# Local attention in a Trainium2 kernel: unpadded P V and scores in four and eight array tiles

## The chip, the cores and the metric

One Trainium2 chip, all 8 cores, one launch. Cores 2b and 2b + 1 both compute batch element b and differ only in which half of the rows they carry through the last two stages. The metric is device microseconds of the slowest core.

Names: TensorE is PE in profile rows, and its weight loads are PEld; VectorE is DVE, ScalarE is ACT, GpSimd is POOL, SyncE is SP.

## The reference

x is (4, 1024, 128). Four layers follow each other, each as x = x + layernorm(layer(layernorm(x))). The second one is what this case is about, with 16 heads of 64, windows of 32 tokens, six times over:

```python
x = attn_layer(shift_tokens(x), Wqkv[i], ...) + x
x = ffn_layer(shift_tokens(x), ...) + x
...
q, k, v = jnp.split(x @ Wqkv, 3, -1)
q, k = l2norm(q) * qs, l2norm(k) * ksc
q = q * cos * scale + rotate_half(q) * sin * scale
k = k * cos / scale + rotate_half(k) * sin / scale
...
# each window of 32 queries sees its own and the preceding 32 keys
sim = jnp.einsum('bhwie,bhwje->bhwij', bq, bk2) * 8.0
sim = jnp.where(mask, -jnp.finfo(sim.dtype).max, sim)
out = jnp.einsum('bhwij,bhwje->bhwie', jax.nn.softmax(sim, -1), bv2)
```

The first layer is a delta-rule recurrence, the third a causal attention, the fourth a mixture of 16 experts.

## The kernel before, in words

The program has four stages. `stage_b` (from line 909) computes the second layer. It works on 48 blocks s of 128 tokens: 6 layers with 8 blocks each (`NJ` = 8, `S` = 48). Two blocks make a feed-forward group f (24 groups).

For one block:

- `qk_proj` and `v_proj` (TensorE, `project`, line 1220): six projections of 512 columns, each as three fp32r matmuls with a split x and W, into the banks PQ0 and PQ1.
- `square` (ScalarE, 1416), `chunk` (VectorE, 1649 and 1652) and `sum_sq` (1660) read a bank; `add` (GpSimd, 1121) and `norm` (1130) finish the rotation and the norm of q and k in SBUF.
- `turn_qk` (TensorE, 1246): 16 transposes into PT0 and PT1. `copy_q` (ScalarE, 1438) writes q into `qTz`, where a 128-row stationary operand holds two heads (head a in rows 64a to 64a + 63) in 64 columns, 32 columns a head, with zeros in the other quarter blocks: two 64-partition copies per bank. `copy_k` (1452, 1453) writes `kT`.
- `scores(s, h)` (TensorE, 1260), h = 0 or 1 for eight heads each: 16 matmuls, stationary `qTz` (128 rows, 64 columns), streaming 64 keys of `kT`. The output takes partitions 0 to 63 or 64 to 127 of PS[h], i alternating: two array tiles of 128 x 64. An fp32 matmul that is not a transpose stands in the trace as two loads and two matmul records.
- `masks` (VectorE, 1708) adds the mask in PSUM, `maxima` (1716) reduces, `shift_out` (1725) subtracts and writes to `Sm` in SBUF, `exps` (ScalarE, 1508), `sums` (1734) and `inverses` (1741) on VectorE, `p_norm` (GpSimd, 1156). Each exists for h = 0 and 1.
- `turn_p` (TensorE, 1272): 8 transposes. `copy_p` (ScalarE, 1519) writes them into the zero-padded `PTz`, again as two 64-partition copies per bank.
- `pv(s, h)` (TensorE, 1290): 16 matmuls, stationary V or VS (V moved by 32 tokens; `shift_v` on SyncE makes it with two DMAs per block), streaming 64 columns of `PTz`; the output alternates between partitions 0 to 63 and 64 to 127 (index a).
- `copy_ot` (ScalarE, 1530), `out_proj` (TensorE, 1304: 8 matmuls into PO0), `residual` (VectorE, 1753).
- For each two blocks the feed-forward layer: `ff_turn`, `ff_back`, `ff_up` (1344), `ff_down` (1355), with `gelu`, `gate` and `ff_residual` around them.

The order on each engine is written out by hand, in a `pair(k)` for each of the four engines that runs two blocks in a software pipeline; k runs over `PAIRS`, and calls for blocks outside 0 to 47 issue nothing. Semaphores order the engines. `take(bank, ...)` makes TensorE wait until the last reader of a PSUM bank is done, before it writes that bank again.

Of the kernel before, what the change touches and what calls it, by code (L numbers as in the profile page):

```python
# [6 lines left out]
ALU = mybir.AluOpType  # L7
ACT = mybir.ActivationFunctionType
AX = mybir.AxisListType
P = 128  # L10
# [892 lines left out]
def stage_b(nc, sem_of, XA, identf, Wqkv, q_scale, k_scale, Wo, ln_g, ln_b, W1, b1, W2, b2, rot_dram, mask_dram, split, front):  # L903
# [31 lines left out]
    with ExitStack() as ctx:  # L935
# [34 lines left out]
        qTz = sb("qTz", [P, NP, 4, 2, WIN])  # L970
# [11 lines left out]
        PTz = sb("PTz", [P, NP, 2, 2, 2, WIN])  # L982
# [23 lines left out]
        scored, masked, max_ready, ps_shifted, exped, p_summed, rinv_ready, p_normed = (  # L1006
            sem("scored"), sem("masked"), sem("max_ready"), sem("ps_shifted"), sem("exped"), sem("p_summed"),
# [14 lines left out]
        PAIRS = range(-8, S // 2 + 11)  # L1022
# [11 lines left out]
        def _(sp):  # L1034
# [34 lines left out]
            sp.wait_ge(zeroed, 8)  # L1069
# [14 lines left out]
        def _(pool):  # L1084
# [51 lines left out]

            def ff_norm(f):
# [21 lines left out]
            def pair(k):  # L1159

                p_norm(2 * k - 10, 1)
                scale_table(2 * k - 7)
                add(2 * k - 8, 3)
                norm(2 * k - 8, 0)
                norm(2 * k - 8, 1)
                add(2 * k - 7, 0)
                norm(2 * k - 8, 2)
                norm(2 * k - 8, 3)
                add(2 * k - 7, 1)
                p_norm(2 * k - 9, 0)  # L1170
                add(2 * k - 7, 2)
                x_low(k - 3)
                add(2 * k - 7, 3)
                scale_table(2 * k - 6)
                p_norm(2 * k - 9, 1)
                norm(2 * k - 7, 0)
                ff_norm(k - 6)
                norm(2 * k - 7, 1)
                w_low(k + 1)
                add(2 * k - 6, 0)  # L1180
                norm(2 * k - 7, 2)
                add(2 * k - 6, 1)
                norm(2 * k - 7, 3)
                add(2 * k - 6, 2)
                p_norm(2 * k - 8, 0)
# [11 lines left out]
            pool.memset(qTz[:, :, :, :, :], 0.0).then_inc(zeroed, 1)  # L1197
# [6 lines left out]
        def _(pe):  # L1204
# [44 lines left out]
            def scores(s, h):  # L1249
# [155 lines left out]
        def _(act):  # L1405
# [12 lines left out]
            def copy_v(s, a):  # L1418
# [4 lines left out]
                if s >= 3:  # L1423
                    act.wait_ge(pv_mm, 2 * s - 4)
# [1153 lines left out]
```

## Time and profile before

| | us |
|---|---|
| median of 3 runs (lowest, highest) | 1126.92 (1124.77, 1132.15) |
| profiled execution, its own time | 1128.81 |
| span of its slowest core, core 0 | 1127.0 |
| spans of all cores | 1112.5 to 1127.0 |

| core 0, whole span | busy us | share |
|---|---|---|
| TensorE matmuls | 900.2 | 80% |
| TensorE weight loads | 760.3 | 67% |
| VectorE | 970.4 | 86% |
| ScalarE | 824.0 | 73% |
| GpSimd | 785.9 | 70% |

`stage_b` runs from about 209 to 1005 us. The shares are means over stages with different limits, so it is the stretch inside that stage that has to be read. Matmul records overlap, and their ends are modelled; a time that the matmuls take of their queue is read from start to start.

### The profile page before, as it was taken

Reading aid. Unit: us, or ns where it says so; the run is one execution under the profiler, and the core shown is the slowest. Engines: PE = TensorE matmul, PEld = TensorE weight load, DVE = VectorE, ACT = ScalarE, POOL = GpSimd, SP = SyncE. Lnnn points to the kernel's source line nnn. Section 1 sums busy time; section 2 is a strip of 40 time slices with the busy share of each in tenths; the row PEclk is TensorE's granted clock in tenths of the full one; section 3 lists DMA queues with packets and bytes.
Section 4 is the critical chain, followed back from the end, with each engine's and each line's share of the span. In section 5 each row is a group of like instructions: output and inputs, shape, how many; then the busy total and the mean of one; then the engine's idle time right before and its main releaser. Section 6 shows DMA issues by size and latency. Waiting matters only on the chain. (4 is left out here: it accounts for less than half of the span.)

```text
span 1127.0 us, 28260 instructions; the slowest of 8 cores (1112.5 to 1127.0 us)
## 1 busy us (share of the span) xinstructions
PE 900.2 (80%) x10175; PEld 760.3 (67%) x10175; DVE 970.4 (86%) x2323; ACT 824.0 (73%) x1716; POOL 785.9 (70%) x763
## 2 busy tenths in 40 slices
PE   3242000289999999999999999999999999966596
PEld 2232000158888888888888888888888888754496
DVE  8988999489999999999999999999999999547634
ACT  4343122369999999999999999999999999744243
POOL 3975545389988888888988888888988887302200
PEclk8556555579999999999999999999999999977699
DMA  2001000341111112121311122021211011014000
GB/s 78 0 1 28 5 5 6 113 103 54 53 38 54 55 53 63 49 58 54 91 54 38 54 79 58 28 58 54 77 39 39 21 40 40 20 27 145 1 1 10
DMA packets 43757, 51.84 MB, mean 46 GB/s; under 512 B 17318, under 2 KB 32228, under 8 KB 43620
## 3 DMA queue, kind: packets, MB, share of 16 engines
q1 hardware_dynamic: 43620, 50.04, 15.9%
q8 instruction: 83, 1.36, 0.5%
q14 instruction: 54, 0.44, 0.1%
HBM read 24.07 MB, written 0.79 MB: 22 GB/s over the span
## 5 line engine op out<-in xcount | busy, mean ns | idle before, releaser
L1121 POOL TENSOR_TENSOR b_qk<-b_qk,b_m 128x512 f32<-128x512 f32 x192 | 247.0, 1287 | 24.3 <-DVE b_m L1652 23.8
L1130 POOL TENSOR_TENSOR b_qk<-b_qk,b_rn 128x512 f32<-128x512 f32 x192 | 199.1, 1049 | 62.8 <-DVE b_rn L1694 62.8
L1649 DVE TENSOR_TENSOR b_qk<-b_PQ,b_tab 128x512 f32<-128x512 f32 x192 | 130.3, 679 | 25.8 <-ACT b_sq L1416 24.5
L1652 DVE TENSOR_TENSOR b_m<-b_PQ,b_tab 128x512 f32<-128x512 f32 x192 | 130.5, 680 | 0.1
L1660 DVE TENSOR_REDUCE b_ss<-b_sq 128x8 f32<-128x512 f32 x192 | 125.7, 675 | 0.9 <-ACT b_sq L1416 0.9
L1416 ACT ACTIVATE b_sq<-b_PQ 128x512 f32<-128x512 f32 x192 | 114.4, 597 | 12.9 <-PE b_PQ L1220 8.7
L1246 PE MATMUL b_PT<-zero_ident,b_qk 128*128 128x128 f32 x768 | 121.4, 281 | 0.9 <-POOL b_qk L1130 0.9
L1156 POOL TENSOR_TENSOR b_Sm<-b_Sm,b_rinv 128x512 f32<-128x512 f32 x96 | 100.4, 1046 | 20.4 <-DVE b_rinv L1741 20.4
L1519 ACT COPY b_PTz<-b_PT 64x512 f32<-64x512 f32 x192 | 111.0, 578 | 4.8 <-PE b_PT L1272 2.8
L1438 ACT COPY b_qTz<-b_PT 64x512 f32<-64x512 f32 x192 | 110.6, 576 | 2.0 <-PE b_PT L1246 0.3
L1260 PEld LDWEIGHTS b_PS<-b_kT,b_qTz 128*64 128x64 f32 x3072 | 96.2, 139 | 18.0 <-issue 16.4
L1260 PE MATMUL b_PS<-b_kT,b_qTz 128*64 128x64 f32 x3072 | 106.2, 225 | 0.6 <-ACT b_kT L1453 0.4
L1246 PEld LDWEIGHTS b_PT<-zero_ident,b_qk 128*128 128x128 f32 x768 | 88.4, 142 | 18.6 <-POOL b_qk L1130 2.0
L1290 PE MATMUL b_PO<-b_PTz,b_VS 128*64 128x64 f32 x1536 | 99.4, 228 | 0.0
L1304 PEld LDWEIGHTS b_PO<-b_OT,b_wo 128*128 128x128 f32 x768 | 93.1, 192 | 3.6 <-ACT b_OT L1530 0.4
L1290 PE MATMUL b_PO<-b_PTz,b_V 128*64 128x64 f32 x1536 | 94.8, 222 | 0.0
L1304 PE MATMUL b_PO<-b_OT,b_wo 128*128 128x128 f32 x768 | 93.6, 275 | 0.1
L1290 PEld LDWEIGHTS b_PO<-b_PTz,b_VS 128*64 128x64 f32 x1536 | 77.5, 137 | 20.7 <-issue 20.5
L1220 PE MATMUL b_PQ<-wh,b_xh 128*128 128x512 f32 x144 | 73.1, 507 | 16.2 <-POOL b_xl L1107 8.5
L1344 PE MATMUL b_PS<-b_xnT,b_w 128*128 128x256 f32 (+1 forms) x288 | 78.4, 398 | 0.7 <-issue 0.7
L1290 PEld LDWEIGHTS b_PO<-b_PTz,b_V 128*64 128x64 f32 x1536 | 78.0, 138 | 0.0
L1220 PE MATMUL b_PQ<-b_wh,b_xh 128*128 128x512 f32 x144 | 71.1, 494 | 0.0
(328 smaller groups left out, 2434.1 us busy)
## 6 DMA issues: line engine op xcount, KB each, us to landing
b_VS<-b_V SPq DMA_DIRECT2D x48, 384.0 KB, 3.5
raw<-in_L_ffn_Wqkv_dram SPq DMA_DIRECT2D x24, 384.0 KB, 5.1
b_VS<-b_V SPq DMA_DIRECT2D x48, 128.0 KB, 3.6
b_wo<-in_L_ffn_Wo_dram SPq DMA_DIRECT2D x6, 512.0 KB
d_w<-in_L_ffn_W_dram SPq DMA_DIRECT2D x2, 1024.0 KB, 9.7
b_w<-in_L_ffn_W_dram SPq DMA_DIRECT2D x6, 341.0 KB
a_X<-in_L_attn_x_dram SPq DMA_DIRECT2D x2, 512.0 KB, 5.4
b_rot<-in_rot_dram SPq DMA_DIRECT2D x1, 768.0 KB, 7.5
```

What stands on the lines that cost most here:

```text
L1121: pool.tensor_tensor(x, x, m2[:, c % 2, :], ALU.add).then_inc(summed, 1)
L1130: pool.tensor_tensor(x, x, rn[:, s % 2, 8 * c:8 * c + 8].unsqueeze(2).broadcast_to([P, 8, DH]), ALU.mult)\
L1220: mm = pe.matmul(bank[:, :], x[:, s // 2 % 2, t0:t0 + P], w[l % 2][:, col:col + 512], start=(n == 0), stop=(n == len(parts) - 1))
L1246: mm = pe.transpose(PT[g % 2][:, p * P:(p + 1) * P], qk[:, s % 2, (4 * g + p) * P:(4 * g + p + 1) * P], identf[:, :])
L1260: mm = pe.matmul(PS[h][HALF * i:HALF * i + HALF, P * p + HALF * u:P * p + HALF * u + HALF], qTz[:, 4 * h + p, w, :, :].rearrange("p a t -> ...
L1290: mm = pe.matmul(out[:, i], v, PTz[:, 4 * h + p, i, a, :, :].rearrange("p u t -> p (u t)"), start=True, stop=True)
L1304: mm = pe.matmul(PO[0][:, 0:P], wo[:, l % 2, p, :], OT[:, p, :], start=(p == 0), stop=(p == NP - 1))
L1416: act.activation(sq[:, c % 2, :], PQ[c % 2][:, :], ACT.Square).then_inc(squared, 1)
L1519: ins = act.copy(PTz[r, 4 * h:4 * h + 4, :, :, u, :].rearrange("p c i a t -> p (c i a) t"), PT[h][r, :].rearrange("p (c t) -> p c t", t=WIN))
L1649: dve.tensor_tensor(qk[:, s % 2, c * 512:(c + 1) * 512].rearrange("p (h d) -> p h d", d=DH), src, ctab, ALU.mult)
L1652: dve.tensor_tensor(m2[:, c % 2, :].rearrange("p (h a d) -> p h a d", a=2, d=DH // 2), swapped, stab, ALU.mult)\
L1660: dve.tensor_reduce(ss[:, 8 * c:8 * c + 8, 0], sq[:, c % 2, :].rearrange("p (h d) -> p h d", d=DH), AX.X, ALU.add)\
```

## The change

Zero padding goes from both attention products. `qT` and `PTu` hold the transposes as they are, in two buffers, each written by one 128-partition copy per bank. `scores(s)` is now one group of 64 matmuls for all 16 heads, each with 64 rows (one head) and 32 stationary columns, streaming 64 keys: eight array tiles of 64 x 32, rows by a, columns by i and b. Even heads go to PS0, odd heads to PS1. `pv(s)` is one group of 64 matmuls with 64 rows (half of the tokens), 64 stationary columns of V or VS and 32 streamed columns: four array tiles of 64 x 64, rows by u, columns by a. The order of the loops is in the diff. For the odd heads (h = 1), `masks` writes to `Sm` in SBUF in place of PSUM, `maxima` reads it there, and a new `shift` on GpSimd subtracts the maximum; for the even heads all stays on VectorE. The two memsets of the padded tiles go (`zeroed` counts to 6 in place of 8). All four orders are written anew, and `PAIRS` begins two later and ends one earlier. The core of the diff; the orders of ScalarE, VectorE and GpSimd are left out, and that of TensorE stands:

```diff
--- before.py
+++ after.py
@@ -967,7 +967,7 @@
-        qTz = sb("qTz", [P, NP, 4, 2, WIN])
+        qT = sb("qT", [P, 2, NP, P])
@@ -979,7 +979,7 @@
-        PTz = sb("PTz", [P, NP, 2, 2, 2, WIN])
+        PTu = sb("PTu", [P, 2, 2, 4, P])
@@ -1003,8 +1003,8 @@
-        scored, masked, max_ready, ps_shifted, exped, p_summed, rinv_ready, p_normed = (
+        scored, masked, max_ready, ps_shifted, sm_shifted, exped, p_summed, rinv_ready, p_normed = (
...
@@ -1019,7 +1019,7 @@
-        PAIRS = range(-8, S // 2 + 11)
+        PAIRS = range(-6, S // 2 + 10)
@@ -1053,7 +1053,7 @@
             def shift_v(s):
-                    sp.wait_ge(pv_mm, 2 * s - 2)
+                    sp.wait_ge(pv_mm, s - 1)
@@ -1134,6 +1134,15 @@
+            def shift(s):
+                if not is_block(s):
+                    return
+                x = half_of(s, 1)
+                pool.wait_ge(max_ready, 2 * s + 2)
+                pool.tensor_tensor(x, x, mx[:, s % 2, 8:16].unsqueeze(2).broadcast_to([P, 8, HALF]), ALU.subtract)\
+                    .then_inc(sm_shifted, 1)
             def ff_norm(f):
@@ -1158,31 +1167,33 @@
             def pair(k):
...
@@ -1194,7 +1205,6 @@
-            pool.memset(qTz[:, :, :, :, :], 0.0).then_inc(zeroed, 1)
@@ -1246,20 +1256,22 @@
-            def scores(s, h):
-                if not is_block(s):
-                    return
-                pe.wait_ge(qk_copied, 4 * s + 3 + h)
-                take(PS[h], ps_shifted, 2 * s + h + 1)
-                for p in range(4):
+            def scores(s):
+                if not is_block(s):
+                    return
+                pe.wait_ge(qk_copied, 4 * s + 4)
+                take(PS[0], ps_shifted, s + 1)
+                take(PS[1], masked, 2 * s + 2)
+                for c in range(4):
-                            w = 2 * u + i
-                            lo = WIN * w
-                            mm = pe.matmul(PS[h][HALF * i:HALF * i + HALF, P * p + HALF * u:P * p + HALF * u + HALF],
-                                           qTz[:, 4 * h + p, w, :, :].rearrange("p a t -> p (a t)"),
-                                           kT[:, 4 * h + p, s % NK, lo:lo + 2 * WIN], start=True, stop=True)
+                            for b in range(2):
+                                for a in range(2):
+                                    r, w, lo = slice(HALF * a, HALF * a + HALF), 2 * u + i, HALF * i + WIN * b
+                                    mm = pe.matmul(PS[a][lo:lo + WIN, P * c + HALF * u:P * c + HALF * u + HALF],
+                                                   qT[r, s % 2, 2 * c + b, WIN * w:WIN * w + WIN],
+                                                   kT[r, 2 * c + b, s % NK, WIN * w:WIN * w + 2 * WIN], start=True, stop=True)
             def turn_p(s, h):
@@ -1273,22 +1285,24 @@
-            def pv(s, h):
-                if not is_block(s):
-                    return
-                pe.wait_ge(p_copied, 2 * s + h + 1)
+            def pv(s):
+                if not is_block(s):
+                    return
+                pe.wait_ge(p_copied, 2 * s + 2)
-                take(PO[h], ot_copied, 2 * s + h + 1)
-                for p in range(4):
+                take(PO[0], ot_copied, 2 * s + 1)
+                take(PO[1], ot_copied, 2 * s + 2)
+                for c in range(NP):
-                            head = 2 * (4 * h + p) + a
-                            v = V[:, s % NV, head, :] if i else VS[:, s % 2, head, :]
-                            out = PO[h][HALF * a:HALF * a + HALF, P * p:P * p + P].rearrange("p (u i t) -> p i u t", u=2, i=2)
-                            mm = pe.matmul(out[:, i], v, PTz[:, 4 * h + p, i, a, :, :].rearrange("p u t -> p (u t)"),
-                                           start=True, stop=True)
+                            for u in range(2):
+                                r = slice(HALF * u, HALF * u + HALF)
+                                v = V[r, s % NV, 2 * c + a, :] if i else VS[r, s % 2, 2 * c + a, :]
+                                lo = HALF * c + WIN * i
+                                mm = pe.matmul(PO[u][HALF * a:HALF * a + HALF, lo:lo + WIN], v,
+                                               PTu[r, s % 2, a, c // 2, HALF * i + WIN * (c % 2):HALF * i + WIN * (c % 2) + WIN], start=True, stop=True)
             def out_proj(s):
@@ -1357,46 +1371,42 @@
             def pair(k):
-                scores(2 * k - 4, 1)
-                v_proj(2 * k - 3, 1)
-                qk_proj(2 * k - 2, 0)
-                out_proj(2 * k - 6)
-                turn_p(2 * k - 5, 1)
-                qk_proj(2 * k - 2, 1)
-                turn_qk(2 * k - 3, 0)
-                ff_back(k - 4)
-                pv(2 * k - 5, 0)
-                ff_up(k - 4, 0)
-                pv(2 * k - 5, 1)
-                turn_qk(2 * k - 3, 1)
+                pv(2 * k - 5)
+                v_proj(2 * k - 2, 0)
+                turn_qk(2 * k - 3, 2)
-                turn_qk(2 * k - 3, 2)
-                ff_down(k - 4)
-                v_proj(2 * k - 2, 0)
-                scores(2 * k - 3, 0)
-                turn_qk(2 * k - 3, 3)
+                ff_down(k - 4)
+                turn_qk(2 * k - 3, 3)
+                qk_proj(2 * k - 1, 1)
-                scores(2 * k - 3, 1)
-                qk_proj(2 * k - 1, 1)
+                scores(2 * k - 3)
-                pv(2 * k - 4, 0)
+                qk_proj(2 * k - 1, 3)
+                pv(2 * k - 4)
-                qk_proj(2 * k - 1, 3)
-                pv(2 * k - 4, 1)
+                out_proj(2 * k - 4)
+                scores(2 * k - 2)
-                scores(2 * k - 2, 0)
+                v_proj(2 * k - 1, 1)
+                qk_proj(2 * k, 0)
+                turn_p(2 * k - 3, 1)
+                ff_back(k - 3)
+                qk_proj(2 * k, 1)
+                turn_qk(2 * k - 1, 0)
+                ff_up(k - 3, 0)
+                turn_qk(2 * k - 1, 1)
@@ -1421,7 +1431,7 @@
-                    act.wait_ge(pv_mm, 2 * s - 4)
+                    act.wait_ge(pv_mm, s - 2)
             def copy_q(s, h):
@@ -1429,24 +1439,20 @@
+                if s >= 2:
+                    act.wait_ge(scored, s - 1)
+                act.copy(qT[:, s % 2, 4 * h:4 * h + 4, :].rearrange("p c t -> p (c t)"), PT[h][:, :]).then_inc(qk_copied, 1)
+            def copy_k(s, h):
+                if not is_block(s):
+                    return
+                act.wait_ge(qk_turned, 4 * s + h + 3)
-                    act.wait_ge(zeroed, 8)
-                if s > 0:
-                    act.wait_ge(scored, 2 * s - 1 + h)
-                for a in range(2):
-                    r = slice(HALF * a, HALF * a + HALF)
-                    ins = act.copy(qTz[r, 4 * h:4 * h + 4, :, a, :].rearrange("p c w t -> p (c w) t"),
-                                   PT[h][r, :].rearrange("p (c t) -> p c t", t=WIN))
-                ins.then_inc(qk_copied, 1)
-            def copy_k(s, h):
-                if not is_block(s):
-                    return
-                act.wait_ge(qk_turned, 4 * s + h + 3)
+                    act.wait_ge(zeroed, 6)
-                    act.wait_ge(scored, 2 * s - 5 + h)
+                    act.wait_ge(scored, s - 2)
@@ -1504,7 +1510,7 @@
-                act.wait_ge(ps_shifted, 2 * s + h + 1)
+                act.wait_ge(sm_shifted if h else ps_shifted, s + 1)
             def copy_p(s, h):
@@ -1512,22 +1518,18 @@
-                if s > 0:
-                    act.wait_ge(pv_mm, 2 * s - 1 + h)
-                for u in range(2):
-                    r = slice(HALF * u, HALF * u + HALF)
-                    ins = act.copy(PTz[r, 4 * h:4 * h + 4, :, :, u, :].rearrange("p c i a t -> p (c i a) t"),
-                                   PT[h][r, :].rearrange("p (c t) -> p c t", t=WIN))
-                ins.then_inc(p_copied, 1)
-            def copy_ot(s, h):
-                if not is_block(s):
-                    return
-                act.wait_ge(pv_mm, 2 * s + h + 1)
+                if s >= 2:
+                    act.wait_ge(pv_mm, s - 1)
+                act.copy(PTu[:, s % 2, h, :, :].rearrange("p c t -> p (c t)"), PT[h][:, :]).then_inc(p_copied, 1)
+            def copy_ot(s, u):
+                if not is_block(s):
+                    return
+                act.wait_ge(pv_mm, s + 1)
-                act.copy(OT[:, 4 * h:4 * h + 4, :], PO[h][:, :].rearrange("p (c t) -> p c t", t=P)).then_inc(ot_copied, 1)
+                act.copy(OT[:, :, HALF * u:HALF * u + HALF], PO[u][:, :].rearrange("p (c t) -> p c t", t=HALF)).then_inc(ot_copied, 1)
             def ff_copy(f):
@@ -1576,52 +1578,52 @@
             def pair(k):
...
@@ -1703,9 +1705,14 @@
-                dve.wait_ge(scored, 2 * s + h + 1)
+                dve.wait_ge(scored, s + 1)
-                dve.tensor_tensor(raw, raw, mask[:, 1 if s % NJ == 0 else 0, :].unsqueeze(1).broadcast_to([P, 4, P]), ALU.add)\
+                dst = raw
+                if h == 1:
+                    if s >= 2:
+                        dve.wait_ge(p_turned, 2 * s - 3 + h)
+                    dst = Sm[:, s % 2, 4 * h:4 * h + 4].rearrange("p c u k -> p c (u k)")
+                dve.tensor_tensor(dst, raw, mask[:, 1 if s % NJ == 0 else 0, :].unsqueeze(1).broadcast_to([P, 4, P]), ALU.add)\
             def maxima(s, h):
@@ -1713,17 +1720,18 @@
-                dve.tensor_reduce(mx[:, s % 2, 8 * h:8 * h + 8], PS[h][:, :].rearrange("p (g k) -> p g k", k=HALF), AX.X, ALU.max).then_inc(max_ready, 1)
-            def shift_out(s, h):
-                if not is_block(s):
-                    return
-                dve.wait_ge(max_ready, 2 * s + h + 1)
+                src = PS[h][:, :].rearrange("p (g k) -> p g k", k=HALF) if h == 0 else half_of(s, h)
+                dve.tensor_reduce(mx[:, s % 2, 8 * h:8 * h + 8], src, AX.X, ALU.max).then_inc(max_ready, 1)
+            def shift_out(s):
+                if not is_block(s):
+                    return
+                dve.wait_ge(max_ready, 2 * s + 1)
-                    dve.wait_ge(p_turned, 2 * s - 3 + h)
-                dve.tensor_tensor(half_of(s, h), PS[h][:, :].rearrange("p (g k) -> p g k", k=HALF),
-                                  mx[:, s % 2, 8 * h:8 * h + 8].unsqueeze(2).broadcast_to([P, 8, HALF]), ALU.subtract)\
+                    dve.wait_ge(p_turned, 2 * s - 3)
+                dve.tensor_tensor(half_of(s, 0), PS[0][:, :].rearrange("p (g k) -> p g k", k=HALF),
+                                  mx[:, s % 2, 0:8].unsqueeze(2).broadcast_to([P, 8, HALF]), ALU.subtract)\
             def sums(s, h):
@@ -1816,62 +1824,59 @@
             def pair(k):
...
-            dve.memset(PTz[:, :, :, :, :, :], 0.0).then_inc(zeroed, 1)
```

## Rows read from the trace of the kernel before

**Rows 1.** Busy us by stretch: PE, PEld, DVE, ACT, POOL, then granted clock, DMA share, GB/s

```profile
320.00:920.00 600.00, 600.00 (x7551) 513.67 (x7547) 567.77 (x1262) 561.16 (x1130) 523.33 (x495) 1.00 0.19 53
```

**Rows 2.** Waits of TensorE's weight loads, 320 to 920 us: total, times, longest

```profile
PEld b_PO L1290 <- issue: 16.7, 77, 0.4
```

**Rows 3.** Timeline of TensorE, 607 to 633 us: start, length, group

```profile
607.30 0.60 PE L1272 MATMUL b_PT<-zero_ident,b_Sm 128*128 128x128 f32 x4
607.83 2.09 PE L1260 MATMUL b_PS<-b_kT,b_qTz 128*64 128x64 f32 x64
609.84 0.50 PE L1220 MATMUL b_PQ<-b_wh,b_xh 128*128 128x512 f32 x1
...
611.34 1.95 PE L1304 MATMUL b_PO<-b_OT,b_wo 128*128 128x128 f32 x16
...
618.05 0.34 PE L1290 MATMUL b_PO<-b_PTz,b_VS 128*64 128x64 f32 x4
...
619.13 0.66 PE L1246 MATMUL b_PT<-zero_ident,b_qk 128*128 128x128 f32 x4
...
629.86 1.15 PE L1260 MATMUL b_PS<-b_kT,b_qTz 128*64 128x64 f32 x32
630.94 0.50 PE L1220 MATMUL b_PQ<-b_wh,b_xh 128*128 128x512 f32 x1
...
631.75 0.60 PE L1272 MATMUL b_PT<-zero_ident,b_Sm 128*128 128x128 f32 x4
632.10 0.48 PE L1220 MATMUL b_PQ<-b_wh,b_xh 128*128 128x512 f32 x1
```

**Rows 4.** Groups by shape, 320 to 920 us: records, busy us and mean ns

```profile
L1290 PE MATMUL b_PO<-b_PTz,b_V 128*64 128x64 f32 x1244 | 76.8, 222 | 0.0
L1260 PEld LDWEIGHTS b_PS<-b_kT,b_qTz 128*64 128x64 f32 x2432 | 75.5, 138 | 13.3 <-issue 13.3
L1304 PE MATMUL b_PO<-b_OT,b_wo 128*128 128x128 f32 x608 | 74.0, 275 | 0.0
L1304 PEld LDWEIGHTS b_PO<-b_OT,b_wo 128*128 128x128 f32 x608 | 73.8, 192 | 2.6
```

**Rows 5.** Busy us of line 1290 alone: PE, PEld, records in flight in brackets

```profile
618.07:618.10 0.03, 0.03 (x2) 0.03 (x2) 1.00 0.02 4
618.10:618.13 0.03, 0.03 (x2) 0.03 (x4) 1.00 0.06 9
618.13:618.15 0.02, 0.02 (x2) 0.02 (x4) 1.00 0.03 6
618.15:618.17 0.02, 0.02 (x4) 0.02 (x6) 1.00 0.03 6
```

**Rows 6.** Timeline of TensorE, 252.8 us

```profile
252.81 1.98 PE L1260 MATMUL b_PS<-b_kT,b_qTz 128*64 128x64 f32 x32
```

**Rows 7.** Busy us by stretch, columns as in rows 1

```profile
251.00:255.00 4.00, 3.60 (x37) 2.72 (x38) 3.22 (x9) 2.46 (x8) 4.00 (x4) 0.58 0.00 1
```

**Rows 8.** Groups of the other engines by shape, 320 to 920 us, as rows 4

```profile
L1121 POOL TENSOR_TENSOR b_qk<-b_qk,b_m 128x512 f32<-128x512 f32 x153 | 196.9, 1287 | 16.5 <-DVE b_m L1652 16.4
L1130 POOL TENSOR_TENSOR b_qk<-b_qk,b_rn 128x512 f32<-128x512 f32 x154 | 159.8, 1049 | 53.0 <-DVE b_rn L1694 53.0
...
L1660 DVE TENSOR_REDUCE b_ss<-b_sq 128x8 f32<-128x512 f32 x154 | 100.9, 675 | 0.0
...
L1519 ACT COPY b_PTz<-b_PT 64x512 f32<-64x512 f32 x152 | 87.9, 578 | 2.9 <-PE b_PT L1272 1.4
...
L1708 DVE TENSOR_TENSOR b_PS<-b_PS,b_mask 128x512 f32<-128x512 f32 x76 | 52.5, 691 | 2.8 <-PE b_PS L1260 0.6
L1725 DVE TENSOR_TENSOR b_Sm<-b_PS,b_mx 128x512 f32<-128x512 f32 x77 | 52.5, 682 | 0.7
...
L1530 ACT COPY b_OT<-b_PO 128x512 f32<-128x512 f32 x76 | 45.7, 602 | 0.0
```

**Rows 9.** Timeline of GpSimd, 217.7 us

```profile
217.68 1.81 POOL L1197 MEMSET b_qTz<- 128x2048 f32 x1
```

More of the change, by code:

```diff
@@ L1620, in pair @@
-                x_high(k + 3)
-                copy_k(2 * k + 3, 1)
-                square(2 * k + 5, 0)
-                copy_v(2 * k + 4, 1)
-                copy_p(2 * k + 2, 0)
+                exp_table(k - 3)
+                copy_v(2 * k, 0)
+                seed_log(2 * k)
+                copy_q(2 * k - 1, 1)
+                exps(2 * k - 2, 1)
+                seed_exp(2 * k)
+                seed_square(2 * k)
+                w_high(k + 4)
+                square(2 * k + 1, 0)
+                copy_k(2 * k - 1, 0)
@@ new lines, in pair @@
+                copy_v(2 * k, 1)
+                copy_k(2 * k - 1, 1)
+                square(2 * k + 1, 1)
+                copy_p(2 * k - 2, 0)
+                copy_p(2 * k - 2, 1)
+                square(2 * k + 1, 2)
+                x_high(k + 1)
+                copy_q(2 * k, 0)
+                copy_q(2 * k, 1)
+                square(2 * k + 1, 3)
+                exps(2 * k - 1, 0)
+                copy_ot(2 * k - 2, 0)
+                ff_copy(k - 2)
+                copy_ot(2 * k - 2, 1)
@@ new lines, in pair @@
+                exps(2 * k - 1, 1)
+                copy_k(2 * k, 0)
+                copy_k(2 * k, 1)
+                seed_log(2 * k + 1)
+                seed_exp(2 * k + 1)
+                seed_square(2 * k + 1)
+                copy_v(2 * k + 1, 0)
+                copy_v(2 * k + 1, 1)
+                copy_p(2 * k - 1, 0)
+                square(2 * k + 2, 0)
+                norm_out(k - 2)
+                copy_p(2 * k - 1, 1)
+                exps(2 * k, 0)
+                copy_q(2 * k + 1, 0)
@@ new lines, in pair @@
+                shift_out(2 * k - 5)
+                maxima(2 * k - 5, 1)
+                chunk(2 * k - 3, 2)
+                sums(2 * k - 5, 0)
+                sum_sq(2 * k - 3, 2)
+                ff_stats(k - 4)
+                inverses(2 * k - 5, 0)
+                ff_moments(k - 4)
+                sum_sq(2 * k - 3, 3)
+                ff_variance(k - 4)
+                sums(2 * k - 5, 1)
+                clamp(2 * k - 3)
+                inverses(2 * k - 5, 1)
+                chunk(2 * k - 3, 3)
@@ L1824, in pair @@
+                defect(2 * k - 3)
+                offset(2 * k - 3)
+                root(2 * k - 3)
+                masks(2 * k - 4, 0)
+                masks(2 * k - 4, 1)
+                maxima(2 * k - 4, 0)
+                residual(2 * k - 6)
+                shift_out(2 * k - 4)
+                chunk(2 * k - 2, 0)
+                tail(k - 4)
+                sum_sq(2 * k - 2, 0)
+                sums(2 * k - 4, 0)
                 maxima(2 * k - 4, 1)
-                shift_out(2 * k - 4, 1)
@@ L1826, in pair @@
[L1826 to L1828 removed]
                 chunk(2 * k - 2, 1)
                 sum_sq(2 * k - 2, 1)
[L1831 to L1840 removed]
+                chunk(2 * k - 2, 2)
```

174 lines of the change are left out of this document (58 added, 116 removed).

## The prediction

> **What bounds the kernel now.** I read first the busy times by stretch. From 320 to 920 us TensorE is busy in all 600.00 us, VectorE in 567.77, ScalarE in 561.16, GpSimd in 523.33 [rows 1]. A busy TensorE row can hide gaps, so I read the waits of its queue next: in those 600 us the matmuls have no entry at all, and the weight loads' longest is 16.7 us of "issue" ahead of P V, in 77 pieces of 0.22 us on average and 0.4 at most [rows 2] (the scores have the like). These are the moments at which the array goes over from full size to half-wide tiles. So TensorE's own work is the bound, with VectorE 5% and ScalarE 6% behind it. out_proj has 16 records in a block of 128 tokens and 608 in the 600 us: 38 blocks, 15.79 us each [rows 4].
>
> Then I read TensorE's timeline, start to start, since that is what an instruction takes of the queue. A scores half of 16 matmuls (32 records: each fp32 matmul that is not a transpose is two records) runs from 629.86 to 630.94, 1.08 us; two halves together run from 607.83 to 609.84, 2.01 us [rows 3]. So 16 more matmuls cost 0.93 us, 0.058 us each, and every group has a fixed 0.15 us on top. A P V half runs from 618.05 to 619.13, 1.08 us again [rows 3]. In front of a tiled group four transposes take 0.53 us (607.30 to 607.83), in front of a projection 0.35 us (631.75 to 632.10): going over to tiles costs a further 0.18 us [rows 3].
>
> **Why one matmul takes 0.058 us.** This decides the case. By shape, a record that streams 64 columns shows 222 ns, 128 columns 275; a load of 64 columns shows 138, of 128 columns 192 [rows 4]. So a column costs 0.83 ns in a pass and 0.84 ns in a load: 53 ns for 64, 27 ns for 32. All of these have 128 rows; that 64 rows cost the same is taken over from them. On the full array one pass follows the other: the 16 records of out_proj span 1.95 us, (1.95 - 0.275)/15 = 0.112 us apart [rows 3, 4], which is 106 ns of columns and 5 ns on top. A 64-column matmul has two such passes in one tile, 2 x (53 + 5) = 116 ns. That it costs 58 shows two tiles at work.
> How do they share the queue? In program order the two records of one matmul stand behind each other, and the next matmul, in the other tile, comes third. Yet in P V two records are in flight up to 618.15, and from there four: they start in pairs, within one stretch of 0.02 us [rows 5]. The second of a pair can't be the second pass of the same matmul, as that would have to wait 53 ns for its tile. It is the other tile's first pass, which has gone past a waiting record. The loads do the same: two in flight up to 618.10, then four. So each tile takes its own work, 58 ns a pass, and TensorE picks ahead in its queue. I take this over to four and eight tiles. 128 records in 16 rounds of eight then leave 58/8 = 7 ns from start to start; the pairs show 10 or less.
> [...]
>
> **The change, part by part.**
> Scores, 64 matmuls in a block in place of 32, in one group: 8 in each of 8 tiles, each 2 passes with 64 streamed columns and loads of 32. 8 x 2 x 0.058 + 0.15 = 1.08 us. Before: (2.01 + 2 x 1.08)/2 = 2.09. Less by 1.01. Bounds: 1.08, and 128 x 0.029 + 0.15 = 3.86 (records no closer than today's average of 29 ns).
> P V, 64 matmuls in one group: 16 in each of 4 tiles, streaming 32 columns (27 ns) but loading V or VS with 64 (53 ns), so the load sets the pace: 16 x 2 x 0.058 + 0.15 = 2.01 us. Before 2 x 1.08 = 2.16. Less by 0.15. Bounds: 16 x 2 x 0.032 + 0.15 = 1.17 (the pass alone) and 3.86.
> Groups: 4 in two blocks where there were 7, 1.5 goings-over less per block: 1.5 x 0.18 = 0.27 less.
> TensorE: 15.79 - 1.01 - 0.15 - 0.27 = 14.4 us a block.
> ScalarE: the copies out of the transposes, eight of 64x512 per block at 578 ns, become four of 128x512; the nearest row, a 128x512 copy out of PSUM, is 602 ns [rows 8]. 4.6 us less 2.4: 561.16/38 = 14.8 us becomes 12.6.
> VectorE: the odd heads' shift leaves (682 ns; about 0.60 start to start). The odd heads' mask now writes to SBUF and their maximum reads it there. Neither form is in the trace; a tensor_tensor out of PSUM takes 691 ns into PSUM and 682 into SBUF, and a reduction out of SBUF 675 [rows 8], so the bounds are some 0.02 us off and on; I take 0. 567.77/38 = 14.9 us becomes 14.3.
> GpSimd: one more tensor_tensor with a broadcast operand; the same shape took 1049 ns, with two full operands 1287 [rows 8]. I take 1.05, as this one has a broadcast operand too: 523.33/38 = 13.8 becomes 14.8 us, 15.1 at most.
> So what is late next is GpSimd, with 14.8, and TensorE and VectorE 0.4 to 0.5 behind. Three engines within 3% of each other don't reach their sum: now TensorE is full with VectorE at 95%. I allow 0.3 us of waits, 15.1 us a block. 0 would be the lower bound, and 0.9 leaves nothing of the gain.
> The rest I cost at nothing, and this is its cover. The odd heads' way is longer by 1.05 - 0.60 us and one crossing between engines; the calls that use its result stand most of a block later. Their mask now waits for both transposes of the block two before (behind it on VectorE stand shift_out and the chunks), due a block earlier. copy_v and copy_k wait for a whole block's P V or scores. The single P V group waits for the second half of the probabilities as well, and for PO0, which out_proj of the block before holds until VectorE's residual has read it; behind it stands all of TensorE, and its cover is the 0.7 us a block by which TensorE is now ahead. Where that is gone, it costs up to the 0.45 us of the longer way. SP's two transfers of V per block hang on the same event as before, and its queue is not moved. Of the two memsets that go, GpSimd's took 1.81 us at 217.68 [rows 9], VectorE's stood ahead of the first projections: 0, at most 1.8 us of gain.
>
> 48 x (15.1 - 15.79) = -33 us. On the profiled execution's 1128.81 that is 1096; the median of the runs shown is 1.9 lower: **1094 us**. Its own range, from 14.8 to 15.45 a block: 1080 to 1111.
>
> **Rivals.**
> A: records come no closer than now on average, be it that tiles that hold a waiting pass stop the queue once there are more than two, or that instructions are handed out no faster over a long group. Both groups take 3.86 us: 7.72 - 4.25 - 0.27 = +3.2 a block, TensorE 19.0, the others idle 4 us, +154: **1279 us**. For it: nothing in the trace runs closer than 29 ns for long, and the pairs are short. Against it: the pairs themselves. It decides once scores take over 2.5 us with P V at 2.0, which has TensorE back at 15.8 a block.
> [...]
> B, on the slower side for another reason: tiles that differ only in rows share the way of their weights. In P V only the two column halves then load side by side: 64 x 0.058 + 0.15 = 3.86, +1.70; scores load 32 columns (27 + 5 ns) over four column strips, 32 x 0.032 = 1.02 + 0.15 = 1.17, -0.92. With -0.27 TensorE has 16.3 us a block, +0.51: +24, **1151 us**. The trace has no row tiles, so nothing speaks for it or against it.
> C: TensorE is relieved, and GpSimd's new place in the chain eats it. Today its longest waits are for rn, 53.0 us in the 600 [rows 8]; if half of its 76.67 us of idle time (600 - 523.33) stays, that is 1.0 us a block: 14.8 + 1.0 = 15.8, **1127 us**, no change. Against it: all four orders are new, and the waits of an engine that was 13% idle tell little.
>
> **Chances.** The forecast 0.70, A 0.12, B 0.10, C 0.08. Faster by over 1% (about what a measurement of this kernel can tell from no change) 0.70, within 1% 0.08, slower by over 1% 0.22. The range of 8 in 10 takes in C and the near side of B: 1080 to 1145.
>
> **What would show it.** Right: the 128 records of a scores group in 0.9 to 1.3 us and those of P V in 1.9 to 2.2; GpSimd's new shift at 1.05 us and GpSimd busy for 95% or more, with the fewest waits of all; ScalarE down to some 83%, with one copy of 0.6 us where two stood. Wrong: groups of 3.9 us (A), P V alone at 3.9 us (B), or the period near 15.8 us with TensorE waiting for ScalarE's copies and GpSimd for rn (C).

## The result, and the profile after

The changed kernel took 1143.07 us (median of 4 runs, 1141.89 to 1149.06), the kernel before 1128.76 on the same chip: ratio 1.0139, 95% interval 1.0087 to 1.0191. It is slower by 1.4%, where 1094 us was forecast. Some executions have a die at a lower granted clock and take longer (of the kernel before one took 1240.31 us, with 0.76 to 0.77 on one die and 0.89 to 0.90 on the other); ratios leave these out, a run with too few others has none, and of the profile of e9 only cores 4 to 7 are read. The profiled execution took 1149.06 us; its slowest core, core 3, spans 1147.3, and the eight cores lie between 1121.1 and 1147.3 where those of before lay between 1112.5 and 1127.0.

Busy times by stretch first, core 3 (columns as in rows 1):

```profile
320.00:920.00 600.00, 559.57 (x12164) 485.77 (x12163) 537.02 (x1193) 448.45 (x954) 545.75 (x522) 0.97 0.19 54
```

TensorE, full in [rows 1], is idle for 40 of 600 us, and no other engine is full either: GpSimd 91%, VectorE 90%, ScalarE 75%. No engine is the bound by its own work, so the waits have to be read. The timeline of TensorE (start, length, group) in two places:

```profile
546.80 1.48 PE L1272 MATMUL b_PS<-b_kT,b_qT 64*32 64x64 f32 x128
548.22 0.66 PE L1284 MATMUL b_PT<-zero_ident,b_Sm 128*128 128x128 f32 x4
...
551.08 0.32 PE L1304 MATMUL b_PO<-b_PTu,b_VS 64*64 64x32 f32 x8
...
553.08 0.44 PE L1329 MATMUL b_PS<-zero_ident,b_XB 128*128 128x128 f32 x2
...
510.37 1.02 PE L1272 MATMUL b_PS<-b_kT,b_qT 64*32 64x64 f32 x79
515.24 0.97 PE L1272 MATMUL b_PS<-b_kT,b_qT 64*32 64x64 f32 x49 [3.85 <-issue]
516.15 1.11 PE L1284 MATMUL b_PT<-zero_ident,b_Sm 128*128 128x128 f32 x4
```

Where nothing stops them, the 128 score records take 1.42 us and those of P V 2.00 us (551.08 to 553.08). But at 510.37 the same group stops after 79 records and goes on 3.85 us later. "issue" means that no engine released it. The waits of TensorE's queue over the 600 us (total, times, longest):

```profile
PE b_PS L1272 <- issue: 22.4, 10, 5.3
PE b_PO L1304 <- issue: 10.9, 11, 5.3
PE b_PT L1284 <- issue: 2.5, 2, 2.2
PE b_PQ L1230 <- issue: 2.1, 1, 2.1
```

On its core 0 the kernel before has no such row at all [rows 2]. The groups wait for their semaphores ahead of their first matmul, so one that stops in its own middle has none to wait for; what it can lack is its next instruction. The DMA part of the two pages, before and then after (queue, packets, MB, share of 16 engines):

```profile
q8 instruction: 83, 1.36, 0.5%
```

```profile
PE 869.0 (76%) x16319; PEld 741.7 (65%) x16319; DVE 947.7 (83%) x2274; ACT 697.1 (61%) x1524; POOL 828.1 (72%) x810
...
q1 hardware_dynamic: 43620, 50.04, 15.6%
q8 instruction: 131, 2.15, 0.8%
```

The program is brought in by DMA while it runs. 2.15 MB in 131 packets is 16,384 bytes a packet. Matmul records went from 10,175 to 16,319, and each comes with a load: 12,288 instructions more for 48 packets more, 256 a packet. A block's scores are 256 instructions, one whole packet, used up in 1.42 us; its P V are another 256, used up in 2.00. Before, from 320 to 920 us, 256 instructions in a row never lasted less than 7.0 us (start to start over 128 records; after: 1.41 at the least, under 4.4 in a quarter of all places).

What moved on core 3 ahead of a late packet shows in its DMA view, for 506 to 511 us and for the moment at which the packet for the stop at 510 was brought:

```profile
GB/s 12 14 13 13 14 12 14 14 12 14 10 15 13 13 14 12 14 13 11 17 13 13 14 13 13 14 13 13 14 13 14 14 12 14 14 11 15 13 14 14
DMA packets 593, 0.07 MB, mean 14 GB/s; under 512 B 593, under 2 KB 593, under 8 KB 593
...
DMA packets 142, 0.17 MB, mean 186 GB/s; under 512 B 107, under 2 KB 107, under 8 KB 141
...
q8 instruction: 1, 0.02, 6.2%
```

Those 593 packets are of the `load_scales` of the next layer (eight transfers of 128 packets of 128 bytes). They crawl at 14 GB/s, nothing else moved in those 5 us, and the instructions came in a packet that began at 512.8 us and landed at 513.7; TensorE went on at 515.2. The other stops look the same: at all 14 places on core 3, from 320 to 920 us, where two records start more than 1 us apart, an instruction packet had landed 1.3 to 1.6 us before TensorE went on. The four longest stops of core 3 (382, 511, 641 and 769 us) all stand beside the reload of a layer's scales.

To add up the stops I took, wherever the program passes into another packet, TensorE's start-to-start gap beyond 0.25 us, from 280 to 1000 us. Before: 0.3 us on seven cores, 3.8 on one. After: 34 to 50 us, 47.5 on core 3. The cores part by it: the four with 34 to 38 us of stops (0, 2, 4 and 6) span 1121.1 to 1131.7 us, the four with 46 to 50 span 1141.8 to 1147.3. So the stops aren't slack. 1143 - 47 = 1096 is 2 us from the forecast; that is a hint at best, as part of it is chance (a second term of the sum was off too, see e7).

The other engines' rows, by shape, answer to [rows 8]:

```profile
L1143 POOL TENSOR_TENSOR b_Sm<-b_Sm,b_mx 128x512 f32<-128x512 f32 x38 | 39.8, 1047 | 17.6 <-DVE b_mx L1724 17.2
...
L1523 ACT COPY b_PTu<-b_PT 128x512 f32<-128x512 f32 x74 | 43.7, 591 | 48.5 <-PE b_PT L1284 48.5
...
L1715 DVE TENSOR_TENSOR b_Sm<-b_PS,b_mask 128x512 f32<-128x512 f32 x38 | 25.9, 681 | 0.0
```

### The profile page after: what moved, and what is told of

Read it like the earlier page. It is cut to its first block and busy times, and to the rows that moved or that the text cites. A ratio compares the mean times of both kernels' runs of the same rounds, so it can differ in the third digit from the quotient of the medians.

```text
span 1147.3 us, 40208 instructions; the slowest of 8 cores (1121.1 to 1147.3 us)
## 1 busy us (share of the span) xinstructions
PE 869.0 (76%) x16319; PEld 741.7 (65%) x16319; DVE 947.7 (83%) x2274; ACT 697.1 (61%) x1524; POOL 828.1 (72%) x810
## 3 DMA queue, kind: packets, MB, share of 16 engines
q1 hardware_dynamic: 43620, 50.04, 15.6%
q8 instruction: 131, 2.15, 0.8%
## 5 line engine op out<-in xcount | busy, mean ns | idle before, releaser
L1256 PEld LDWEIGHTS b_PT<-zero_ident,b_qk 128*128 128x128 f32 x768 | 97.3, 146 | 20.5 <-issue 5.6
L1304 PE MATMUL b_PO<-b_PTu,b_VS 64*64 64x32 f32 x3072 | 99.1, 223 | 10.1 <-issue 9.4
L1304 PEld LDWEIGHTS b_PO<-b_PTu,b_VS 64*64 64x64 f32 x3072 | 85.7, 137 | 28.9 <-issue 27.8
L1304 PE MATMUL b_PO<-b_PTu,b_V 64*64 64x32 f32 x3072 | 97.9, 222 | 2.8 <-issue 2.8
L1272 PE MATMUL b_PS<-b_kT,b_qT 64*32 64x64 f32 x6144 | 75.5, 227 | 30.4 <-issue 29.5
L1523 ACT COPY b_PTu<-b_PT 128x512 f32<-128x512 f32 x96 | 56.7, 590 | 66.0 <-PE b_PT L1284 66.0
L1435 ACT COPY b_V<-b_PQ 128x512 f32<-128x512 f32 x96 | 56.5, 588 | 63.3 <-PE b_PQ L1230 63.1
L1272 PEld LDWEIGHTS b_PS<-b_kT,b_qT 64*32 64x32 f32 x6144 | 65.1, 106 | 40.2 <-issue 35.9
L1304 PEld LDWEIGHTS b_PO<-b_PTu,b_V 64*64 64x64 f32 x3072 | 85.8, 138 | 3.4 <-issue 3.4
L1532 ACT COPY b_OT<-b_PO 128x512 f32<-128x512 f32 x96 | 54.4, 598 | 39.1 <-PE b_PO L1304 39.1
```

The costliest lines, as they stand in the source:

```text
L1256: mm = pe.transpose(PT[g % 2][:, p * P:(p + 1) * P], qk[:, s % 2, (4 * g + p) * P:(4 * g + p + 1) * P], identf[:, :])
L1272: mm = pe.matmul(PS[a][lo:lo + WIN, P * c + HALF * u:P * c + HALF * u + HALF], qT[r, s % 2, 2 * c + b, WIN * w:WIN * w + WIN], kT[r, 2 * c ...
L1304: mm = pe.matmul(PO[u][HALF * a:HALF * a + HALF, lo:lo + WIN], v, PTu[r, s % 2, a, c // 2, HALF * i + WIN * (c % 2):HALF * i + WIN * (c % ...
```

## The experiments

Theory F: TensorE starves for instructions, because twice as many of them in a dense group are used up faster than packets come, and data packets hold the packets up. Rival G: another engine or the new orders set the period, and the stops are slack.

The table gathers, from the traces, the median over the eight cores of the period (out_proj to out_proj, over blocks 8 to 40) and the range of the stop sums. e7 stands in the text.

| run | ratio to before (95%) | period, us | stops, us |
|---|---|---|---|
| before | 1 | 15.69 | 0.3 to 3.8 |
| after | 1.0139 (1.0087 to 1.0191) | 15.84 | 34 to 50 |
| e1 | 1.0046 (1.0014 to 1.0077) | 15.56 | 26 to 35 |
| e2 | 1.0332 (1.0275 to 1.0389) | 16.18 | 41 on core 6, the one with most |
| e3 | 1.0162 (1.0126 to 1.0197) | 15.91 | 24 on core 1 |
| e4 | 1.0007 (0.9991 to 1.0023) | 15.69 | none inside scores and P V |
| e5 | none | 15.55 | 30 to 37 |
| e6 | 1.0313 (1.0269 to 1.0356) | 16.29 | 24, 31 on two cores |
| e8 | 0.9730 (0.9686 to 0.9774) | 14.90 | 1 to 20 |
| e9 | 1.0013 (0.9982 to 1.0044) | 15.58 (cores 4 to 7) | 32 to 38 (cores 4 to 7) |
| e10 | 0.9883 (0.9846 to 0.9921) | 15.43 | 24 to 32 |
| e11 | 0.9837 (0.9778 to 0.9896) | 15.04 | 7 to 31 |
| e12 | none (one run, 1309.23 us) | 19.23 | 2 to 11 |

**e1 and e4: no reload of the scales, after and before.**

```diff
-                if 1 <= l < DEPTH - 1 and s % NJ == 0:
-                    load_scales(l + 1)
```

> The changed kernel with one thing left out: the rows of q and k scales of layers 2 to 5 are not loaded again in the middle of the stage (8 transfers of 128 packets of 128 bytes each, four times; the blocks of these layers use the scales of layers 0 and 1). Theory F (TensorE's own instructions come late, because each packet of them waits behind such small data packets): the four stalls of 4.1 to 5.6 us inside groups of `scores` and `pv` at 382, 511, 641 and 769 us fall to the usual 1 us or less, so about 17 to 20 us go: 1124 us. Rival G (the period of the new orders and GpSimd's 14.9 us a block set the end, and the stalls are slack that another engine would have cost anyway): less than 3 us go, 1141 us.

> The kernel before, with the scales of layers 2 to 5 not loaded again (those layers use the scales of layers 0 and 1). Theory F: the kernel before needs 83 instruction packets where the changed one needs 131, and showed 0.3 us of stall inside its groups, so nothing is gained: within 2 us of the kernel before. If the reloads cost by themselves (whatever TensorE's instructions do), it is 15 to 20 us faster, as in the changed kernel.

The changed kernel gained 0.9%, 10 us; the kernel before gained nothing. The same transfers cost only where TensorE's instructions are dense: G is out for this part. The gain is half of what I expected. The longest wait of the slowest core fell to 2.7 us, but the sum of stops fell by 11 to 21 us only on the four cores that had 46 to 50; on the others, with 34 to 38, it hardly moved.

**e2 and e3: P V padded again, with and without the reloads.**

```diff
-    mm = pe.matmul(PO[u][HALF * a:HALF * a + HALF, lo:lo + WIN], v, PTu[r, ...], ...)
+    mm = pe.matmul(out[:, i], v, PTz[:, a, c // 2, i, c % 2, :, :].rearrange("p u t -> p (u t)"), ...)
```

> The changed kernel with P V alone put back to 32 zero-padded matmuls a block (one group of 64 records; scores stay 64 matmuls in eight tiles; ScalarE writes the padded probabilities in two copies a bank again). TensorE's array time of the group is the same by the before's cost (32 x 0.058 + 0.15 = 2.0 us against 2.00 us measured for the four tiles), but its instructions are halved: 24 of the 48 added packets of 16,384 bytes go. Theory F: the stalls fall to about half, 1143 - 25 = 1118 us, range 1105 to 1128. Rival H (the unpadded groups themselves are what costs, instructions arriving late only because of the reloads of scales): the reload stalls stay, 1143 - 5 to 10 us. Rival G (GpSimd and the orders bound): within 3 us of 1143, or later by ScalarE's added 1.1 us a block.

> Both edits at once: P V padded again, and the scales of layers 2 to 5 not loaded again (layers 2 to 5 use those of layers 0 and 1). Theory F: nearly no stall inside TensorE's groups is left, and the time is what the prediction gave without them, 1096 to 1103 us. Rival G: 1138 us or more.

Both missed: 1165.61 and 1146.06 us. The P V group took its 2.02 us without any stop, as expected, yet the kernel became slower. In e3 the transposes of q and k take 2.27 us of TensorE's time a block where e1 has 1.67. What ended the idle time ahead of them (us, times), in e3:

```profile
  issue: 10.2, 38
  POOL b_qk L1128: 6.2, 16
  ACT b_PTz L1523: 2.6, 12
```

and in e1:

```profile
  issue: 2.8, 5
  POOL b_qk L1128: 0.2, 1
```

So there TensorE waits for other engines. ScalarE has two copies a bank again, in an order written for one, and `PTz` has one buffer where `PTu` has two. Which of the two it is was not separated. The edit changed two things, so the time of these runs can't speak for F or against it. The places of the stops can: gaps of over 0.25 us inside P V fell from 12 to 17 a core to 2 at the most, and inside the scores, left as they were, 11 to 14 of 14 to 17 stayed.

**e5 and e9: the same work, transfers moved.** In e5 the eight transfers of scales go out over six blocks; in e9, besides:

```diff
                 if s % 2 == 0 and m < NWP * DEPTH:
+                    if s > 0:
+                        sp.wait_ge(scored, s)
                     split.load_raw(sp, m)
```

> The changed kernel, computing all that it did, with the eight transfers of a layer's scales issued over six blocks (two, two, one, one, one, one) and not together in one block. Theory F (a packet of TensorE's instructions waits behind the burst): the four stalls of 4.1 to 5.6 us become stalls of 1 to 2 us, which gives what leaving the reloads out gave, about 8 to 10 us: ratio to the kernel before 1.004 to 1.007. Rival I (it is the sum of small data packets, not their burst): the same as the changed kernel, 1.012 to 1.016.

> The changed kernel, computing all that it did, with the scales' transfers spread over six blocks and, besides, each transfer of projection weights (384 KB) held back until the scores of the block before are done, so that it no longer starts right behind the shifted copy of V (512 KB). Theory F: the stalls of 2.1 to 2.8 us at instruction packets that waited 9 to 11 us behind both transfers (some 6 of them, 13 us) shrink to about 1 us each: 5 to 8 us faster than with the spread scales alone, ratio to the kernel before 0.993 to 1.000. Rival I (only the bytes in sum count): as with the spread scales alone, 1.003 or more.

e5 took 1131.64 us beside 1128.24 for the kernel before, and has no ratio; its period, 15.55, is that of e1 (15.56), and its longest wait at the scores 2.5 us. So of the scales' cost it is the burst that counts, not the packets in sum. e9 reached 1.0013, just outside what F gave (0.993 to 1.000), with the period of e5: holding the weights back shows no gain of its own. The 9 to 11 us of its expectation are not shown as a wait: at such stops in the changed kernel (core 3, 449, 481, 611 and 806 us) the packets of instructions began to move 10.4 to 11.3 us apart, and when they were asked for stands in no view. Both compute everything, and win back what the change had lost; neither beats the kernel before.

**e6: groups cut in two,** another group between the halves, same instructions.

> The changed kernel with each group of 64 matmuls cut into two of 32, with one other group between (turn_p between the two halves of `scores`, `ff_up` or `qk_proj` between those of `pv`). [...] Theory F: the stall sum of some 35 us outside the scale reloads falls by 15 to 25 us, the four goings-over more a pair of blocks cost 4 x 0.15 = 0.6 us, 24 times, so 14 us: together 0 to 11 us faster than the changed kernel, with the stalls seen smaller in the trace. Rival G (the stalls are slack of another engine's bound): stalls and time both stay or the time grows by the goings-over alone, some 14 us.

A miss: 1164.17 us. The stops fell to 24 and 31 us on the two cores read, but `turn_qk` rose from 1.71 to 1.98 us a block (median of the cores), `ff_up` from 1.15 to 1.32 and the scores and P V themselves from 1.41 + 2.00 to 1.58 + 2.12 where no stop falls into them. That is more than the four goings-over, and which wait took it wasn't followed up. The cut was made for 256 instructions in a row to last longer, and did little of it: they still lasted 1.7 to 2.0 us at the least, and under 4.4 in 22 to 23% of all places.

**e7, e11 and e8: half the instructions, same columns.**

```diff
-    for u in range(2): ... mm = pe.matmul(PS[a][lo:lo + WIN, P * c + HALF * u:P * c + HALF * u + HALF], qT[...], kT[..., 64 columns])
+    for u in range(1): ... mm = pe.matmul(PS[a][lo:lo + WIN, P * c:P * c + P], qT[...], kT[..., 128 columns])
```

> The changed kernel with the scores as 32 matmuls of 128 columns instead of 64 of 64 columns, in the same eight tiles (the two halves of a bank's 128 columns then come from one query block: the second 64 columns are left out as such and hold other products). The columns that the array moves are the same, the instructions of the group half: 24 of 131 packets go. Nothing else is changed. Theory F: the group takes 1.1 to 1.5 us, the stall sum falls from 47 to some 20 to 28 us and the time with it: 1118 to 1126 us, ratio 0.991 to 0.998. Rival G: no gain from fewer instructions, ratio 1.010 or more.

> The kernel with wide scores once more (second half of the score columns left out as such), for its ratio. Theory F, now with the 1.09 us that its score group took: ratio 0.960 to 0.980, a stall sum of 7 to 21 us.

> As the run with wide scores, and P V too as 32 matmuls of 64 columns in the same four tiles (only those that read V; those that read the shifted V are left out). Instructions fall to 83 packets, as in the kernel before, and TensorE's array time by up to 0.9 us a block. It shows what the other engines allow when TensorE neither stalls nor bounds. Theory F with the prediction's bound (GpSimd and the orders allow a block in 15.1 us): 1092 to 1100 us, ratio 0.968 to 0.975. Rival G: another chain (the softmax through ScalarE, GpSimd and VectorE) holds a block at 15.7 us or more whatever TensorE does: ratio 1.00 or more. Rival J (neither binds): a block in 14.2 us, 1060 us, ratio 0.94.

e7 took 1122.48 us in the median and 1101.82 at the least, and has no ratio, so e11 repeats it: 0.9837, 3% or some 34 us below the changed kernel, with 24 packets less. G is out; the gain is somewhat less than expected of e11. Not all of it is stops: the score group itself is shorter, which is 48 x 0.32 = 15 us, and the stop sums are some 20 us smaller. TensorE's timeline in e7, core 2:

```profile
541.62 1.16 PE L1272 MATMUL b_PS<-b_kT,b_qT 64*32 64x128 f32 x64
542.71 0.66 PE L1284 MATMUL b_PT<-zero_ident,b_Sm 128*128 128x128 f32 x4
```

1.09 us from start to start for the same columns that took 1.42 in twice the instructions. So the eight tiles could stream the scores' columns in the forecast 1.08 us; the changed kernel's extra 0.33 us goes with the number of its instructions. Its trace shows where: a round of eight records, one to a tile, takes 56 ns in the best of the first four rounds (the first 32 records, 6 to 7 ns apart inside a round) and 66 ns or more in every later one; a round of e7, with twice the columns, takes 109 ns. Whether the matmuls set that pace or their loads, which e7 halves too, wasn't separated.

e8 has the 83 packets of the kernel before: 1096.48 us. Busy times by stretch of e7, core 2, and of e8, core 0:

```profile
320.00:920.00 600.00, 583.79 (x10614) 496.33 (x10613) 577.28 (x1291) 496.22 (x1036) 589.30 (x563) 1.00 0.20 56
```

```profile
320.00:920.00 600.00, 582.26 (x7964) 485.49 (x7964) 576.43 (x1288) 486.68 (x1030) 585.24 (x560) 0.92 0.20 56
```

Now GpSimd is at 98%, as forecast for the changed kernel, and a block takes 14.90 us in the median, 0.2 under the 15.1 of the prediction. TensorE's P V is 1.0 us a block shorter in e8 than in e7 (1.15 for 2.17) and the period nearly the same (medians 14.90 for 14.95): where the granted clock is 1.00 (core 0 from 576 us), the bound has passed to GpSimd, busy in 341.86 of 344 us. Rival J, 14.2 us, is out.

**e10: no shifted copies of V,** nor reloads; P V reads V for both parts.

> The changed kernel without the shifted copies of V (512 KB a block; P V reads V for both of its parts) and without the reloads of the scales of layers 2 to 5: left out are those transfers, while every engine issues the same instructions as before. Theory F in full (the time until a packet of TensorE's instructions has come is mostly time behind data packets): the stall sum falls below 15 us and the time to 1105 us or less, ratio below 0.98. Theory F with a floor (request, transfer and restart take 4 us even on idle queues, and 256 instructions that run in 1.4 or 2.0 us starve TensorE anyway): 15 to 25 us of stalls stay, 1112 to 1122 us, ratio 0.985 to 0.995.

0.9883, in the range of the theory with a floor: with half of the bytes gone from the data queue (24.34 MB for 50.04) the stops still add up to 24 to 32 us. So most of them don't need the shifted V or the scales beside them; 256 instructions in 1.4 or 2.0 us outrun the supply with little else on the queues. At these stops TensorE went on about 1.5 us after its packet had landed, and 2.2 to 3.2 us (2.5 in the median) after the packet began to move. When a packet is asked for stands in no view, so the rest of its way is not known; the 4 us of the theory with a floor was the author's estimate, which no run shows. Yet e10 is 1.6% faster than e1 while its stop sum is only some 3 us smaller. Its median core is 9 us shorter (1108.4 for 1117.7). What makes up the rest stays open.

**e12: eight matmuls in a row to one tile.**

```diff
-    for c ... for u ... for i ... for b ... for a:
+    for i ... for b ... for a ... for c ... for u:
```

> The changed kernel with the scores' loops turned: eight matmuls in a row go to the same tile, then eight to the next, and so on, 64 in all. If the tiles work side by side because TensorE picks ahead only over a few instructions: each run of eight in one tile takes 8 x 0.058 = 0.46 us and the group 3.7 us instead of 1.41, some 110 us more in all, 1250 us. If it picks ahead far enough to see the other tiles' work, or the order in the tiles does not matter: 1.4 us and 1143 us.

```profile
613.66 5.98 PE L1272 MATMUL b_PS<-b_kT,b_qT 64*32 64x64 f32 x128
619.57 0.66 PE L1284 MATMUL b_PT<-zero_ident,b_Sm 128*128 128x128 f32 x4
```

5.91 us, 46 ns a record, four times the 1.42, and longer than either theory gave. The 3.7 us had counted one pass of 0.058 us for each of the 64 matmuls, which have two: 128 passes one after the other would be 7.4 us. The trace shows what lies between: inside one tile the records start 56 ns apart, and at each of the seven changes of tile a run of eight starts some 28 ns apart, as the end of one tile's work and the start of the next overlap. And the stops fell to 2 to 11 us, with all the 131 packets; only P V still uses 256 instructions up in 2.0 us.

How often a group stops follows how dense the instructions are. From the traces of all eight cores, 280 to 1000 us (38 blocks in e12, 43 to 46 in the others):

| run | 256 instructions in a row under 4.4 us, share of places | least, us | stops inside scores and P V, a core |
|---|---|---|---|
| before | 0 | 6.2 | 0 or 1 |
| e8 | under 1% | 3.3 | 0 to 4 |
| e12 | 9 to 10% | 2.0 | 3 to 10 |
| e7 | 11 to 12% | 2.0 | 10 to 15 |
| e2 | 13 to 14% | 1.4 | 11 to 15 |
| after | 25% | 1.4 | 26 to 34 |

That is F from its other side. The 4.4 us is a mark for counting, not a measured limit. e6 stands outside the order: at 22 to 23% it has 12 to 17 stops inside its half groups; those between the halves aren't in that count.

## Why the prediction was wrong, point by point

- The bound [rows 1, 2] was right, and P V was sized rightly: 2.01 us forecast, 2.00 measured where no stop fell into it. Rival B is out with that.
- Each tile takes its own work, at 7 ns from start to start: right for the first 32 records of a group, as long as neighbours in the program go to different tiles. "TensorE picks ahead in its queue" was told too widely: in e12, of the 16 records of a tile, only a run of eight overlaps with a neighbour at a change of tile (28 ns a record there, 56 inside the tile).
- The cost of a column, 0.83 ns, and the 53 and 58 ns made of it were estimates from the mean lengths of records of two shapes [rows 4]. The runs bear them out. With 64 columns the records of one tile start 56 ns apart (e12), with 128 columns a round over eight tiles takes 109 ns (e7): 0.83 ns for each column more. That 64 rows cost what 128 do shows in the same 56 ns, and in P V, where a round of four records, one to a tile, takes 58 ns, as a pair took in the kernel before. That P V's loads of 64 columns set its pace, and not its 32 streamed ones, agrees with e8, which streams 64 under the same loads and takes 58 ns a round as well, though nothing separates the loads from another pace common to both. The 27 ns for 32 columns stay an estimate: no group here both loads and streams 32.
- The costing took the 58 ns for the array's time, with no pace of handing out beside it. The rows speak for that at 29 ns a record and above: 32 records stand with 1.15 us at a clock of 1.00 [rows 3] and with 1.98 where it was 0.58 on average [rows 6, 7]. It was carried over to 7 ns, four times as dense, where the number of instructions does show. The scores term was 0.33 us a block too small (1.08 forecast, 1.41 measured without a stop; e7 gives 1.09). Rival A had a pace of handing out in it, at a price eight times too high.
- The step that failed: "TensorE: 15.79 - 1.01 - 0.15 - 0.27 = 14.4 us a block". It counts what instructions cost in the array and takes their coming for free. The row that says otherwise, the 83 instruction packets, stood on the page of before, and 256 instructions in 1.42 us against 7.0 could have been worked out from the group sizes. Stops of 34 to 50 us, 0.7 to 1.0 us a block, stand in its place. With the 0.33 above that is an estimated 14.4 + 0.33 + 0.7 to 1.0 = 15.4 to 15.7 us; the cores' periods are 15.5 to 16.2, so up to 0.5 us a block on the worst cores stays open. The packets' landings, the two groups of cores, and e7, e8, e11 and e12 with fewer or slower instructions show that late instructions are the cause, e1 with e4 that the burst of scales is some 10 us of it.
- What is late next: GpSimd, in 14.8 us of its own with 0.3 of waits. With few instructions short (e8), 14.90 in all. This part of the sum held, and so did the engine rows: the shift 1047 ns for the assumed 1.05 us, the copy 591 for 602, the mask into SBUF 681 for 682 to 691. ScalarE was to come down to 83% and came to 75% in the changed kernel and 81% in e8. Rival C is out: in e8 GpSimd doesn't keep its old idle time. (Rival A's own sum, 3.2 us in 48 blocks, gives 1281 us and not 1279.)
- The wide range's upper end, 1145, held the result only because two rivals of other causes had been put into it. That is luck.

## What to carry to other kernels

Count a rewrite's instructions as well as their cycles. Here twice the instructions went into two thirds of the time for the scores, and into nearly the same time for P V. Groups that used 256 of them up in 1.4 or 2.0 us stopped often, and a kernel that never took less than 6.2 us hardly ever did; only e8, with 3.3 us at the least, lies between. Where a change goes that way, look on the page of before at the instruction queue, and ahead of the change at how the dense groups and the small-packet transfers fall together. Interleave tiles from one matmul to the next (1.42 us for a group of 128 records, 5.91 tile by tile), and keep bursts of 128-byte packets out of a stage with such groups: spreading each burst of eight transfers over six blocks brought the period from 15.84 to 15.55 us here, where the kernel before has 15.69.

## What the runs showed of the hardware

- Between eight tiles, fp32 records of 64 columns start 6 to 7 ns apart inside the first rounds and 11 ns apart over a group of 128 (after; 17 ns with 128 columns over a group of 64, e7); in one tile they start 56 ns apart, and a group of eight matmuls to a tile in turn takes 46 ns a record (e12).
- TensorE's program comes in packets of 16,384 bytes, 256 instructions, which share the 16 DMA engines with the data (after: 0.8% of them for q8, 15.6% for q1). Behind 128-byte packets at 14 GB/s one stop lasted 3.85 us on top of its group's own pace (after, core 3); in e2, where the shifted V fell beside the scales, 10 us on core 6. TensorE went on 1.3 to 1.6 us after its packet had landed, at the 14 longest stops of core 3.
- In e8 the granted clock over 320 to 920 us was 0.92, in e7 on core 2 1.00, with TensorE 97% busy in both; out_proj took 2.12 us a block in e8 against 1.83. The clock of e8's core 0 was 0.81 from 320 to 575 us and 1.00 from 576 to 920. In the first stretch TensorE was busy in 255.00 of 255 us, GpSimd in 242.38, and a block took 15.4 us; in the second they were busy in 326.26 and 341.86 of 344 us, and a block took 14.6. So at 0.81 TensorE was the bound, and the 14.90 us are the mean of both.
